# A second of the four key tiles of the probabilities turned in blocks on VectorE and placed by DMA

### What does this kernel compute?

```python
sim = jnp.einsum('bhnd,bhmd->bhnm', q, k) * DH ** (-0.5)
a = jax.nn.softmax(sim, axis=-1)
o = jnp.einsum('bhnm,bhmd->bhnd', a, v)
```

### Which lines change?

Two key tiles of each head, not one, go by way of VectorE and DRAM. `turned_b` and `turned_s` hold one pair in place of two, at the same size. A block turn covers 512 columns in place of 256, each spill transfer 128 KB in place of 64 KB, and two loads per head stand in place of one. TensorE and ScalarE have four steps of turns and copies in a pair in place of six. All planned times (the tables at the head of the file) are new, and with them the order on every engine; of them only the lines about the turned probabilities are shown.

```diff
 PAIR_TIMES = {
     True: {
...
-        "t": (1.796, 2.235, 2.281, 3.875, 4.72, 4.99),
-        "tc": (2.726, 2.963, 3.016, 3.501, 3.689, 4.988),
-        "av": (17.679,),
-        "o": (25.265,),
-        "rd": (10.636,),
-        "b": (2.446, 3.519, 4.854, 7.942),
-        "bs": (1.317, 1.906),
-        "bl": (3.94, 7.887),
+        "t": (2.479, 2.699, 2.953, 5.014),
+        "tc": (2.45, 2.849, 2.914, 3.301),
+        "av": (18.44,),
+        "o": (21.749,),
+        "rd": (11.902,),
+        "b": (0.885, 2.514, 5.228, 5.811),
+        "bs": (2.923, 4.104),
+        "bl": (7.682, 9.015),
...
     False: {
...
-        "t": (2.255, 2.717, 2.814, 3.96, 4.33, 4.736),
-        "tc": (1.48, 2.399, 3.001, 3.344, 3.953, 4.53),
+        "t": (2.021, 2.251, 3.681, 3.94),
+        "tc": (2.149, 2.21, 2.842, 4.404),
...
-        "b": (0.762, 2.265, 3.03, 5.022),
-        "bs": (-0.039, 2.862),
-        "bl": (4.484, 8.963),
+        "b": (-2.444, 2.079, 3.469, 4.577),
+        "bs": (0.066, 1.093),
+        "bl": (7.528, 10.977),
...
+BY_DMA = 2
...
-        turned_b = sb("turned_b", [P, 2, 2, N])
+        turned_b = sb("turned_b", [P, 2, BY_DMA, N])
...
             def spill_turned(g, head):
 
                 sp.wait_ge(S["b_made"], at("b_made", "b", g, 2 + head))
-                if g >= 2:
-                    sp.wait_ge(b_in[head], 16 * (g - 1))
-                keys = turned_s[g % 2, head].rearrange("(c k) (b n) -> b k c n", k=BLK, n=P)
+                if g:
+                    sp.wait_ge(b_in[head], 16 * BY_DMA * g)
+                keys = turned_s[head].rearrange("(m k) (b n) -> b k m n", k=BLK, n=P)
                 for b in range(QT):
-                    sp.dma_start(keys[b], turned_b[b * BLK:(b + 1) * BLK, g % 2, head, :].rearrange("k (c n) -> k c n", n=P)
+                    sp.dma_start(keys[b], turned_b[b * BLK:(b + 1) * BLK, head, :, :].rearrange("k j (c n) -> k (j c) n", n=P)
                                  ).then_inc(b_spilled[head], 16)
 
             def load_turned(g, head):
...
-                sp.dma_start(probsT[:, KT - 1, head, :], turned_s[g % 2, head]).then_inc(b_in[head], 16)
+                for j in range(BY_DMA):
+                    sp.dma_start(probsT[:, KT - BY_DMA + j, head, :], turned_s[head, j * P:(j + 1) * P, :]
+                                 ).then_inc(b_in[head], 16)
...
-                    if kt < KT - 1:
+                    if kt < KT - BY_DMA:
                         pe.wait_ge(S["pt_made"], at("pt_made", "tc", g, 2 * kt + head))
                     else:
-                        pe.wait_ge(b_in[head], 16 * (g + 1))
+                        pe.wait_ge(b_in[head], 16 * BY_DMA * (g + 1))
...
-                    act.wait_ge(S["pj_full"], at("pj_full", "t", old, 2 * (KT - 1 - 1) + head))
+                    act.wait_ge(S["pj_full"], at("pj_full", "t", old, 2 * (KT - BY_DMA - 1) + head))
...
-                if g >= 2:
-                    dve.wait_ge(b_spilled[head], 16 * QT * (g - 1))
-                elif g == 0:
+                if g:
+                    dve.wait_ge(b_spilled[head], 16 * QT * g)
+                else:
...
-                out = turned_b[:, g % 2, head, :].rearrange("p (c n) -> p c n", n=P)[:, :, cs]
+                out = turned_b[:, head, :, :].rearrange("p k (c n) -> p (k c) n", n=P)[:, :, cs]
                 dve.transpose(out.rearrange("p c (t n) -> p t c n", n=BLK),
-                              rows[:, :, (KT - 1) * P:].rearrange("p t (c n) -> p t c n", n=BLK)
+                              rows[:, :, (KT - BY_DMA) * P:].rearrange("p t (c n) -> p t c n", n=BLK)
                               ).then_inc(S["b_made"], 1)
...
-    turned_s = nc.dram_tensor("turned_s", (2, 2, P, N), F32, kind="Internal").ap()
+    turned_s = nc.dram_tensor("turned_s", (2, BY_DMA * P, N), F32, kind="Internal").ap()
```

More of the change, by code:

```diff
@@ L108 @@
-        "tc": (2.726, 2.963, 3.016, 3.501, 3.689, 4.988),
-        "av": (17.679,),
-        "o": (25.265,),
-        "rd": (10.636,),
-        "b": (2.446, 3.519, 4.854, 7.942),
-        "bs": (1.317, 1.906),
-        "bl": (3.94, 7.887),
+        "q": (-30.361,),
+        "rot_q": (-28.071,),
+        "hi_q": (-21.297,),
+        "lo_q": (-18.142,),
+        "k": (-20.552,),
+        "rot_k": (-20.277,),
+        "hi_k": (-15.858,),
+        "lo_k": (-15.717,),
+        "sm": (-11.781, 0.046),
@@ L115 @@
+        "max": (-9.961, -7.942, -0.913, -0.848),
+        "exp": (-9.031, -7.674, -7.674, -6.382, 0.024, 0.58, 0.642, 0.681),
+        "recip": (3.839,),
+        "r": (5.365,),
+        "rc": (5.913,),
+        "t": (2.479, 2.699, 2.953, 5.014),
[6 more added lines that the diff above has]
+        "bl": (7.682, 9.015),
     },
     False: {
-        "q": (-17.356,),
@@ L118 @@
[L118 to L128, removed]
-        "t": (2.255, 2.717, 2.814, 3.96, 4.33, 4.736),
-        "tc": (1.48, 2.399, 3.001, 3.344, 3.953, 4.53),
-        "av": (17.321,),
@@ L132 @@
-        "o": (28.435,),
-        "rd": (15.325,),
-        "b": (0.762, 2.265, 3.03, 5.022),
-        "bs": (-0.039, 2.862),
-        "bl": (4.484, 8.963),
+        "q": (-18.852,),
+        "hi_q": (-18.947,),
+        "lo_q": (-16.991,),
+        "k": (-18.973,),
+        "hi_k": (-21.614,),
+        "lo_k": (-17.781,),
+        "sm": (-15.455, 0.506),
+        "max": (-11.141, -7.948, -1.362, -0.556),
+        "exp": (-10.956, -7.612, -7.455, -6.664, -1.578, -1.363, 0.415, 0.453),
+        "recip": (4.359,),
@@ L137 @@
+        "r": (5.825,),
+        "rc": (5.704,),
+        "t": (2.021, 2.251, 3.681, 3.94),
+        "tc": (2.149, 2.21, 2.842, 4.404),
+        "av": (17.935,),
+        "o": (24.464,),
+        "rd": (12.101,),
+        "b": (-2.444, 2.079, 3.469, 4.577),
+        "bs": (0.066, 1.093),
+        "bl": (7.528, 10.977),
     },
@@ L140 @@
     True: {
[L141 to L184, removed]
+        "norm0": (-44.212,),
+        "root0": (-41.928, -40.499, -38.767, -38.719),
+        "normalise0": (-38.449,),
+        "turn0": (-34.964,),
+        "shift0": (-36.762,),
+        "high0": (-34.433,),
@@ new lines @@
+        "low0": (-31.441,),
+        "v": (-1.193, 15.26, 15.749, 16.332, 28.683, 47.852, 67.938, 83.289),
+        "bias0": (76.837,),
+        "out": (141.632, 144.671, 147.526, 148.92),
+        "res0": (148.684,),
+        "norm1": (151.434,),
+        "root1": (152.404, 154.409, 156.347, 156.47),
+        "normalise1": (157.387,),
+        "bias1": (153.744,),
+        "turn1": (156.913,),
+        "shift1": (158.652,),
+        "high1": (158.492,),
+        "low1": (159.974,),
+        "load": (168.323,),
@@ new lines @@
+        "cq": (163.032, 167.525, 170.766, 171.206, 181.13, 188.125, 195.566, 200.406),
+        "rot_cq": (160.518, 164.595, 171.76, 173.53, 182.933, 189.843, 196.305, 198.43),
+        "cs": (170.789, 179.877, 198.558, 205.314),
+        "turn_c": (172.753, 182.012, 198.428, 206.626),
+        "cmax": (172.907, 188.729, 198.89, 208.243),
+        "csub": (174.559, 189.959, 201.771, 203.955),
+        "cexp": (177.374, 196.151, 205.309, 207.258),
+        "csum": (182.587, 200.017, 209.838, 210.771),
@@ new lines @@
+        "cnorm": (182.203, 200.287, 205.402, 206.244),
+        "turn_p": (191.506, 203.671, 212.927, 215.065),
+        "cout": (212.672, 218.459, 218.46, 219.069),
+        "res1": (219.42,),
+        "norm2": (219.535,),
+        "root2": (220.177, 220.382, 220.825, 221.483),
+        "normalise2": (223.247,),
+        "bias2": (226.326,),
+        "turn2": (223.707,),
+        "shift2": (225.805,),
+        "high2": (226.532,),
+        "low2": (227.596,),
+        "gate": (228.4, 231.903, 232.072, 234.197),
@@ L185 @@
+        "gelu": (228.254, 228.633, 228.761, 228.908),
+        "fout": (243.8, 246.692, 248.075, 250.063),
+        "res2": (247.972,),
     },
     False: {
[L187 to L229, removed]
+        "norm0": (-44,),
+        "root0": (-42.538, -40.411, -39.218, -38.79),
+        "normalise0": (-38.503,),
@@ new lines @@
+        "turn0": (-34.442,),
+        "shift0": (-37.181,),
+        "high0": (-38.466,),
+        "low0": (-25.332,),
+        "v": (-20.495, -10.455, -10.402, -2, 25.215, 39.572, 56.217, 72.654),
+        "bias0": (66.835,),
+        "out": (141.048, 141.861, 147.624, 148.608),
+        "res0": (150.954,),
+        "norm1": (151.214,),
+        "root1": (151.368, 151.37, 152.418, 155.888),
+        "normalise1": (157.559,),
+        "bias1": (187.221,),
+        "turn1": (156.271,),
+        "shift1": (157.648,),
@@ new lines @@
+        "high1": (156.162,),
+        "low1": (161.773,),
+        "cs": (162.754, 163.922, 177.775, 184.531),
+        "turn_c": (164.964, 166.924, 179.803, 183.231),
+        "cmax": (165.043, 168.359, 181.803, 187.088),
+        "csub": (136.547, 141.677, 194.383, 220.622),
+        "cexp": (168.469, 169.331, 184.613, 188.072),
+        "csum": (170.559, 175.185, 189.032, 192.355),
+        "cnorm": (182.166, 184.993, 220.816, 230.644),
```

(62 more changed lines are left out.)

### What does the profiler show before the change?

The page is one execution under the profiler, slowest core; times in us unless marked ns, Lnnn a source line. Parts: engine busy times, 40 slices in busy tenths (PEclk is TensorE's granted clock), DMA queues, the critical chain, the costliest instruction groups (busy, mean ns, idle before and its releaser), DMA issues.

```text
span 1148.3 us, 20404 instructions
## 1 busy us (share of the span) xinstructions
PE 1056.4 (92%) x6398; PEld 684.3 (60%) x6398; DVE 872.3 (76%) x1881; ACT 775.9 (68%) x1827; POOL 427.7 (37%) x352
## 2 busy tenths in 40 slices
PE   3999999998999999998999989999999999999855
PEld 2666675565755666545665646765666666666454
DVE  7776859997599976999768976687749776786454
ACT  2787756667667676677766767678767787679501
POOL 2755437974389644896106400030002100120021
PEclk9999999999999999999999999999999999999976
DMA  7255443332322322223433394332323333233400
GB/s 202 69 143 162 148 129 111 93 84 69 96 67 74 94 80 77 77 77 97 104 93 109 103 137 135 86 104 63 103 76 102 93 80 97 65 94 76 118 1 9
DMA packets 140746, 108.99 MB, mean 95 GB/s; under 512 B 31456, under 2 KB 110176, under 8 KB 140640
## 3 DMA queue, kind: packets, MB, share of 16 engines
q1 hardware_dynamic: 139920, 106.39, 34.9%
q10 hardware_dynamic: 720, 1.31, 0.4%
HBM read 67.53 MB, written 40.11 MB: 94 GB/s over the span
## 4 chain that ended last, share of the span: by engine, by line
PE 61%; DVE 15%; POOL 12%; ACT 6%; issue 4%; DMA 1%; DVEq 0%; SPq 0%; ACTq 0%
PE o_bank L1060 14%; PE s_pair L1023 13%; PE pj_bank L1034 9%; PE pj_bank L902 5%; POOL rot_b L835 5%; PE pj_bank L1074 4%; PE pj_bank L903 4%; PE pj_bank L904 4%; DVE negmax L1518 4%; POOL cqT L837 3%; PE pj_bank L1108 3%; PE pj_bank L1124 3%; POOL rot_a L837 2%; ACT probs_a L1270 2%; ACT probsT L1280 2%
## 5 line engine op out<-in xcount | busy, mean ns | idle before, releaser
L1518 DVE TENSOR_REDUCE negmax<-s_pair 128x2 f32<-128x1024 f32 x256 | 303.1, 1213 | 82.3 <-PE s_pair L1023 81.7
L1280 ACT COPY probsT<-pj_bank 128x512 f32<-128x512 f32 x384 | 202.6, 600 | 132.4 <-PE pj_bank L1034 132.0
L1060 PE MATMUL o_bank<-probsT,v_sb 128*64 128x512 f32 x1024 | 238.3, 605 | 0.2 <-DMA probsT<-turned_s 0.2
L1270 ACT ACTIVATE probs_b<-s_pair,negmax 128x512 f32<-128x512 f32 x256 | 172.9, 688 | 66.8 <-DVE negmax L1518 66.4
L835 POOL TENSOR_TENSOR rot_b<-rot_b,rope_cs 128x512 f32<-128x512 f32 x95 | 124.8, 1314 | 162.8 <-DVE rot_b L1495 162.8
L1270 ACT ACTIVATE probs_a<-s_pair,negmax 128x512 f32<-128x512 f32 x256 | 174.2, 687 | 13.7 <-DVE negmax L1518 12.3
L859 POOL TENSOR_TENSOR c_probs<-c_probs,c_negmax 128x512 f32<-128x512 f32 x32 | 33.6, 1049 | 344.6 <-DVE c_negmax L1565 344.6
L1034 PE MATMUL pj_bank<-ident,probs_a 128*128 128x128 f32 x768 | 155.2, 284 | 4.6 <-DVE rot_b L1495 1.8
L1060 PEld LDWEIGHTS o_bank<-probsT,v_sb 128*64 128x64 f32 x1024 | 68.8, 138 | 137.2 <-issue 135.6
L1034 PE MATMUL pj_bank<-ident,probs_b 128*128 128x128 f32 x768 | 146.6, 273 | 0.0
L1023 PE MATMUL s_pair<-k_hi,q_hi 64*128 64x512 f32 x512 | 120.9, 461 | 22.7 <-ACT probs_a L1270 21.9
(11 more groups left out here) (182 smaller groups left out, 1954.1 us busy)
## 6 DMA issues: line engine op xcount, KB each, us to landing
turned_s<-turned_b SPq DMA_DIRECT2D x512, 64.0 KB, 1.8
probsT<-turned_s SPq DMA_DIRECT2D x128, 256.0 KB, 2.7
r_sb<-r_s SPq DMA_DIRECT2D x128, 128.0 KB, 3.0
stage<-w SPq DMA_DIRECT2D x11, 256.0 KB, 3.1
vw_s<-x_new SPq DMA_DIRECT2D x8, 256.0 KB, 2.8
vw<-vw_s SPq DMA_DIRECT2D x32, 64.0 KB, 2.3
x_sb<-x SPq DMA_DIRECT2D x4, 256.0 KB, 3.2
probs_a<-w ACTq DMA_DIRECT2D x4, 256.0 KB, 5.4
```

What stands on the lines that cost most here:

```text
L1060: ins = pe.matmul(o_bank[half(head), :], v_sb[:, kt, h * DH:(h + 1) * DH], probsT[:, kt, head, :], start=(kt == 0), stop=(kt == KT - 1))
L1270: act.activation(prob_rows(g, t)[:, head, :], scores("sm", g, t)[:, head, :], ACT.Exp, bias=negmax[:, g % 2, t, head:head + 1], accum_out= ...
L1280: act.copy(by_block(probsT[:, i // 2, i % 2, :]), pj("t", g, i).rearrange("p (t b n) -> p t b n", t=QT, n=BLK)).then_inc(S["pt_made"], 1)
L1518: dve.tensor_reduce(negmax[:, g % 2, t, :], scores("sm", g, t)[:, :, :], AX_X, ALU.max, negate=True).then_inc(S["max_made"], 1)
```

### How long did it take before?

| | |
|---|---|
| time, median of 3 (lowest to highest) | 1151.75 us (1148.79 to 1152.27) |
| the profiled execution: its time / its span | 1150.12 us / 1148.3 us |
| TensorE matmuls busy | 1056.4 us, 92% |
| VectorE busy | 872.3 us, 76% |
| ScalarE busy | 775.9 us, 68% |
| GpSimd busy | 427.7 us, 37% |
| DMA queue that carries nearly all | 139920 packets, 106.39 MB, 34.9% of 16 engines |
| mean granted TensorE clock | 0.980 |
| the 1536 turns of probabilities on TensorE, busy summed | 301.8 us |
| TensorE waiting for exponentials before scores | 21.9 us in 22 waits |
| chain that ended last | TensorE 61%, VectorE 15%, GpSimd 12%, ScalarE 6% |

### Faster or slower?

Run time went up by 2.4%.

The kernel became slower: 1177.51 us (median of 4, 1174.37 to 1182.73) against 1150.52 us (median of 4, 1148.79 to 1152.27) on the same chip. The ratio is 1.0242, with a 95% interval from 1.0205 to 1.0279. The profiled execution took 1174.37 us, with a span of 1172.5 us.

What follows compares the result with a forecast made beforehand. TensorE was taken as the bound nearly everywhere, with VectorE setting the first layer's pace after the change. 1152 us less 33 (some 28 second layer, 5 first), less 3 for turn latency, offset by some waits, gave about 1122 us, range 1095 to 1160.

Steps and rivals of the forecast that it cites:

- The bound: TensorE was said to bound the kernel nearly everywhere: busy 98.6 of 100 us in the second layer, 92 to 95 in the first.
- 57 us of TensorE's turns: On TensorE, 8 of 24 turns per head pair go, 512 in all at 0.11 us each: 57 us.
- The 77 us of copies: On ScalarE, a third of the 384 copies goes: 128 of 0.60 us, 77 us of an engine that isn't the bound.
- +75 us: On VectorE, 256 block turns widen from 256 to 512 columns, 0.417 to about 0.71 us each: 872 to 947 us.
- About 92 of 100 us where it is fullest: In the first layer VectorE was to rise from 86 to about 92 of 100 us and set the pace.
- 28 us of the first layer: First-layer share of the TensorE saving; only 5 us was counted as gain, since VectorE would set the pace there.
- The step that failed: the transfers: Spills land in 1.8 us and loads are planned many microseconds ahead, so doubled transfers should hardly stall anyone.
- waits on later arriving tiles: A deduction from the forecast gain, called "some waits", with no size of its own.
- 0.9 us in each of its 32 pairs: In the second layer, bounded by TensorE, about 0.9 us of each 18 us pair comes off, some 28 us.
- The single buffer: Spilled long before the next pair 17 us later, the one buffer should hardly stall anyone.
- The strongest rival: VectorE delivers row maxima late, TensorE waits for score banks: 0.7 us lost per first-layer pair, 1172 us; slower had chance 0.19.

### Why was the prediction wrong?

1122 us were forecast, 29 us faster; the kernel took 1177.51 us, 27 us slower. The main cause is that the doubled transfers (SBUF to DRAM and back) bring the turned tiles too late for the product with the values. In a kernel that moves only one of the two tiles, with all turns and the new order kept, the time was 1135.07 us, 42 us less than with both and 1.5% less than before the change.

- **The bound.** TensorE was read as the bound before, and rightly: it was busy 92% of the span, and with small transfers the change does gain. It didn't stay so. Afterwards TensorE waited 92.8 us for loaded tiles before the product's instructions, against 1.2 us before, and DMA and SyncE's queue made up 20% of the chain that ended last.
- **What TensorE and ScalarE lose.** 57 us of TensorE's turns were to go, at 0.11 us each. With small transfers its busy time fell from 1056.4 to 1007.1 us, 49 us, near that. In the kernel after it fell by only 25 us, as matmuls of the product ran stretched by waits. The 77 us of copies came out as 66 us, and ScalarE's busy time fell by 64 us (775.9 to 712.1). That ScalarE isn't the bound, so that this is no gain in itself, was argued and not tested.
- **What VectorE gains.** +75 us was forecast; the block turns took 69 us more (102.7 to 171.9 us), and VectorE's busy time rose by 55 us (872.3 to 927.1 us). "About 92 of 100 us where it is fullest" was right: it was 93.71 of 100 us from 200 to 300 us. When VectorE turned only the old width of 256 columns, with the doubled transfers kept, the kernel took 1164.18 us: 13 us of the 1177.51 are due to the longer turns. Of the 28 us of the first layer 5 were counted as won, the rest as lost to VectorE. With small transfers the stretch up to pair 36 took 9.3 us less, so little was indeed to be won there. But that is one trace, and two executions of this same stretch of code (the kernel after, and the one that differs from it only later) lay 8.8 us apart.
- **The step that failed: the transfers.** It was said that a spill lands in 1.8 us, that the loads were planned many microseconds ahead of their use, and that therefore hardly anyone would stall. In the sum the "waits on later arriving tiles" had no number of their own: 1152 less 33 less 3 is 1116, so the forecast of 1122 leaves 6 us for them. Measured, TensorE's waits for these tiles sum to 92.8 us and cover 62 us of the span. The 1.8 us was the duration at the old size, and the distance was taken from the table of planned times, not from the trace. In the trace before, the last load of a pair landed a median 3.8 us before the first matmul that read it. That was the whole margin. The change spent 1.3 us of it on later block turns (1.42 to 2.69 us after the last exponential), 1.4 us on spills and 0.5 us on loads, and 0.3 us on the product needing a loaded tile earlier. In 36 of 62 pairs under 0.5 us was left, against 1 of 62 before. The bytes were also stated too low: "256 KB to 512 KB per pair" is what one of the two heads writes and reads. A pair moves 512 KB before and 1 MB after each way, and the bytes written to HBM rose from 40.11 to 73.66 MB over 64 pairs.
- **Where the second layer's gain went.** 0.9 us in each of its 32 pairs was forecast, 28 us. In its last 23 pairs the change did gain, 8.3 us, and 20.0 us (0.87 in each pair) with small transfers. But in four pairs at the change of layers the kernel lost 16.9 us, and 11.6 us even with small transfers. There SyncE, which issues in one fixed order, spends 12.4 us issuing the loads of the cross keys between a pair's spills and its loads, and 10.2 us on those of the folded values ahead of another pair's spills. The same issues stand in its queue before the change, but the cross keys then come ahead of the pair's spills, and only the last tile of the product waits for a load.
- **The single buffer.** That it would hardly stall anyone held as far as it was tested: with two places in DRAM the kernel took 1179.10 us, no difference; the one in SBUF made VectorE wait once, 6.2 us.
- **The strongest rival.** It put a slower end at 1172 us, close to the measured one, but by another way: late row maxima and waits for score banks. TensorE's wait for the exponentials that free a score bank in fact fell, from 21.9 to 9.8 us. The sign was right for a reason that the trace doesn't bear out, so the closeness is luck. (By its own terms, 0.7 us in 32 pairs, it comes to 1174 us.) A rival with late transfers was not stated, and slower had a chance of only 0.19.
- **The order.** The new order as a whole isn't to blame: with the old one the same kernel took 1186.69 us. That it is free of blame at the change of layers isn't shown: with the loads of the cross keys moved behind the turned tiles of the pair, the four pairs there took 79.9 us in place of 86.5, though the whole kernel, at 1175.05 us, wasn't measurably faster. Nor was the lateness hidden by moving the loaded half of the product 3 to 4 us later. The wait fell to 18.3 us, but VectorE's division and the next scores came late in turn, and the kernel took 1228.11 us.

The Trainium skill, in "DMA: Bandwidth & Descriptors" under "Rules for kernel authors", says to issue a DMA early and to wait on its semaphore late, so that its fixed cost overlaps with compute. The trace agrees: what counted was the 3.8 us between landing and use, and where it shrank to 0.06 us the cost came through. The same page's "Anatomy of one DMA" gives a fit, for the GpSimd path, of about 2.0 us plus bytes at 436 GB/s, by which 64 KB more would be an estimated 0.15 us. These transfers go by SyncE and aren't alone: from 64 KB to 128 KB the median went from 1.8 to 2.4 us, four times that, and the measurement decides.

Two things stay open. The kernel with small transfers has fewer bytes and also two load issues less in a pair, and which of the two counts for more wasn't separated. And its gain was 16 us (1151.21 to 1135.07 on one chip), not the 29 us forecast. The 11.6 us lost at the change of layers are nearly all of that difference in its trace, but no run took them away, so that is a reading of one trace and not shown by experiment.

### What carries over to other kernels?

Before work is moved from a compute engine to a path through DRAM, read in the trace how long before its use the last transfer lands, and subtract from that margin every added stage (a longer producer, more issues, larger transfers, an earlier reader). Planned times in a table are not that margin. The share of the DMA engines (34.9% to 53.3%) says nothing of it: a chain of turn, spill and load can be late with engines that are half idle, and an engine that works in a fixed order stands still behind it. Look at the stages one by one as well: here 16.9 of 24.2 us were lost in 4 of 64 pairs, where other transfers stood in the same queue.

### What did the runs show of the hardware?

**A stall was followed by a slower clock.** In the kernel after TensorE stood still for 7.5 us until 699.1 us. The stretches around it (columns as in the stretches above; the granted clock comes after GpSimd's count):

```profile
680.00:694.40 14.40, 10.18 (x42) 6.31 (x42) 12.34 (x36) 11.70 (x23) 0.00 (x0) 0.88 1.25 159
694.40:704.60 10.20, 5.46 (x8) 1.05 (x8) 0.00 (x0) 0.00 (x0) 0.00 (x0) 0.50 1.14 260
704.60:735.00 30.40, 26.16 (x164) 17.39 (x164) 18.07 (x24) 19.02 (x49) 0.00 (x0) 1.00 0.51 146
```

For 10.2 us the granted clock was 0.50, that is 1.2 GHz in place of 2.4. It fell 2.8 us into the stall and rose again 5.5 us after its end. A matmul of the product took 1.12 us in these rows, against 0.59 us at the full clock, and the last six of this pair took 3.66 us, where the eight before the stall had taken 1.94 us. The mean clock of the profiled executions was 0.980 before the change, 0.969 after it, and 0.967 with small transfers, though that kernel was the fastest. With two levels, these means stand for an estimated 46, 73 and 75 us at 1.2 GHz. How much time that cost as a whole wasn't separated.

**The same transfer lands later in one order than in another.** The broadcast of the inverse sums (128 KB as the view counts, unchanged) landed a median 3.0 us after its issue before, 4.1 us after the change, and 3.3 us with small turned transfers. The doubled traffic alone isn't the reason: with the same doubled transfers in the old order it landed in 3.1 us. There a broadcast is issued a median 1.9 us after the last load of turned tiles, in the kernel after 1.0 us, and with small transfers 0.9 us. Closeness alone isn't the reason either, then. Which mix of the two counts wasn't tested. SyncE's issues are no small item either: eight spills took 3.94 us to issue in the case shown and four loads 2.21 us, which is over a third of the 16.2 us between the last exponential and the product's release. How long an issue takes depends on the transfer: four loads of the cross keys took 5.16 and 7.22 us.
